# Moving the first steps' projection, statistics and key masks in a gated attention block on eight cores

**Trace summary.** One profiled execution on the slowest core, in us unless ns is written; L12 is line 12 of the kernel. 1 busy time (PEld: TensorE's weight loads), 2 busy tenths in 40 slices (PEclk: granted clock), 3 DMA queues, 4 the chain that ended last, 5 costly groups with the idle time before them and its releaser, 6 DMA issues.

```text
span 99.8 us, 2787 instructions; the slowest of 8 cores (98.0 to 99.8 us)
## 1 busy us (share of the span) xinstructions
PE 90.6 (91%) x933; PEld 67.4 (68%) x933; DVE 74.7 (75%) x383; ACT 65.3 (65%) x149; POOL 67.0 (67%) x93
## 2 busy tenths in 40 slices
PE   5957869899999999999999999999999996999790
PEld 2325448586776779777676896888698664787680
DVE  4474688899996858999999788775886697066261
ACT  5023286799986976878978784679573996660520
POOL 7568568979624668894888697729860968922920
PEclk9997599999999999999999999999999999999999
DMA  2988994000000000000000000000010010000011
GB/s 55 154 162 264 334 358 202 9 0 0 0 3 7 0 0 3 7 0 0 3 7 0 0 0 10 0 0 0 24 35 0 0 56 0 7 3 0 0 53 53
DMA packets 3214, 4.51 MB, mean 45 GB/s; under 512 B 256, under 2 KB 2432, under 8 KB 3200
## 3 DMA queue, kind: packets, MB, share of 16 engines
q1 hardware_dynamic: 3200, 4.34, 15.3%
HBM read 3.81 MB, written 0.52 MB: 43 GB/s over the span
## 4 chain that ended last, share of the span: by engine, by line
PE 65%; DVE 19%; ACT 5%; issue 5%; DMA 3%; POOL 1%; ACTq 0%; POOLq 0%; DVEq 0%
PE psB L878 17%; DVE score L692 11%; PE psQ L1008 9%; PE psS L969 7%; PE psS L966 6%; PE psP L1047 6%; DMA xin<-in_x 3%; PE psS L1038 2%; ACT prob L514 2%; PE psQ L1038 2%; PE psP L1038 2%; PE psS L1062 2%; PE psB L913 2%; PE psP L878 1%; DVE score L704 1%
## 5 line engine op out<-in xcount | busy, mean ns | idle before, releaser
L692 DVE CUSTOM_DVE_ANT_0 score<-psS,relA 128x128 f32<-128x128 f32 (+1 forms) x128 | 36.9, 352 | 9.1 <-PE psS L969 9.1
L344 POOL TENSOR_TENSOR score<-negmax,score 128x256 f32<-128x256 f32 (+2 forms) x34 | 26.1, 789 | 16.2 <-DVE negmax L692 16.2
L514 ACT ACTIVATE prob<-psB 128x512 f32<-128x512 f32 x48 | 27.0, 594 | 11.4 <-PE psB L878 11.0
L878 PE MATMUL psB<-cst,score 128*128 128x128 f32 x192 | 28.0, 280 | 1.3 <-ACT prob L514 0.9
L878 PEld LDWEIGHTS psB<-cst,score 128*128 128x128 f32 x192 | 20.7, 141 | 9.5 <-issue 5.6
L506 ACT ACTIVATE score<-score,negmax 128x128 f32<-128x128 f32 (+1 forms) x54 | 20.9, 452 | 2.8 <-DVE negmax L692 2.8
L1008 PE MATMUL psQ<-prob,vst 128*32 128x256 f32 (+1 forms) x256 | 12.1, 329 | 0.0
L969 PE MATMUL psS<-kM,qT 32*128 32x256 f32 x128 | 11.4, 397 | 0.0
L966 PE MATMUL psS<-kM,qT 32*128 32x128 f32 x128 | 10.1, 332 | 1.4 <-DVE score L704 0.7
L692 DVE DVE_READ_ACCUMULATOR2_ANT negmax<- 128x1 f32 x128 | 10.4, 82 | 0.0
L1008 PEld LDWEIGHTS psQ<-prob,vst 128*32 128x32 f32 x256 | 7.2, 109 | 4.1 <-issue 1.3
(11 more groups left out here) (129 smaller groups left out, 140.8 us busy)
## 6 DMA issues: line engine op xcount, KB each, us to landing
relA<-in_rel_qk SPq DMA_DIRECT2D x4, 512.0 KB, 9.3
cst<-in_consts SPq DMA_DIRECT2D x1, 704.0 KB, 10.0
xin<-in_x SPq DMA_DIRECT2D x4, 128.0 KB, 6.0
out<-yo SPq DMA_DIRECT2D x3, 128.0 KB, 1.9
cst<-in_consts SPq DMA_DIRECT2D x1, 256.0 KB, 8.8
cst<-in_consts SPq DMA_DIRECT2D x1, 200.5 KB, 3.9
out<-yo SPq DMA_DIRECT2D x2, 64.0 KB, 1.6
```

Source lines behind the costliest of these rows:

```text
L344: ins = nc.gpsimd.tensor_tensor(rows, top, rows, ALU.subtract)
L514: nc.scalar.activation(prob[:, g % HELD, i], bank[f"psB{i % 2}"][:], ACT.Exp).then_inc(s_prob, 1)
L692: ins = nc.vector.tensor_tensor_reduce(out=score[:, g % 2, j, keys], in0=bank[f"psS{j}"][:, keys], in1=relA[:, n % HEADS, SEQ - (t + 1) * ...
L878: return nc.tensor.transpose(dst, src, ident)
```

**Old kernel.**

- time before: 100.89 us (median of 3 runs, 100.86 to 101.02)
- profiled execution: time 101.6 us; span of its slowest core 99.8 us, of the others 98.0 to 98.4 us
- PE busy: 90.6 us, 91%
- VectorE busy: 74.7 us, 75%
- ScalarE busy: 65.3 us, 65%
- GpSimd busy: 67.0 us, 67%
- chain that ended last: PE 65%, DVE 19%, ACT 5%, issue 5%, DMA 3%, POOL 1%
- PE busy, DVE busy, 10 to 13 us: 2.21 of 3.00, 2.12 of 3.00 us; granted clock 0.60
- PE busy, DVE busy, 20 to 24 us: 3.96 of 4.00, 4.00 of 4.00 us; granted clock 1.00

**Computes.**

```python
def _L0_attn_ref(x, ...):                    # E = 128, H = 16 heads of 8, S = 256
    xn = _layernorm(x, ln1_g, ln1_b)
    q, k, v = jnp.split(xn @ in_proj_w.T + in_proj_b, 3, axis=-1)
    ...
    scores = jnp.einsum('bhqd,bhkd->bhqk', q, k) / np.sqrt(HD) + mask[None]   # causal, relative positions
    attn = jax.nn.softmax(scores, axis=-1)
    o = jnp.einsum('bhqk,bhkd->bhqd', attn, v)
    ...
    x = x + (o @ out_w.T + out_b)
    xm = _layernorm(x, ln2_g, ln2_b)
    return x + jax.nn.relu(xm @ w1.T + b1) @ w2.T + b2

def _L0_ffn_ref(x, W_r, W_k, W_v, mu_r, mu_k):
    x_prev = jnp.concatenate([zeros, x[:, :-1, :]], axis=1)
    xr = mu_r * x + (1.0 - mu_r) * x_prev
    xk = mu_k * x + (1.0 - mu_k) * x_prev
    r = jax.nn.sigmoid(xr @ W_r.T)
    return r * (jnp.square(jax.nn.relu(xk @ W_k.T)) @ W_v.T)

xn = _layernorm(x)                           # x: 32 x 256 x 128, float32
out = x + _L0_attn_ref(xn, ...) * _silu(_L0_ffn_ref(xn, ...))
```

**Modification.** Step 0: TensorE transposes the first-normed batch 1 (`turn_normed(1)`) ahead of the plainly normed batches 0 and 1, which now lie in the two halves of psP and are evicted by one ScalarE operation of 512 columns in place of two of 256; psQ holds only the first. The eviction of `turned(1)` no longer waits for the plain transposes. The statistics of batches 2 and 3 go from step 0 to step 1, and what hangs on them (power, norms, transposes and evictions) a step later as well, the transposes of batch 3 to the end of step 4 and its evictions to step 5. The differences of the mixing branch go from step 2 to step 0 on GpSimd, the bias product and `add_biases` to step 3. The masks of batch 1's keys are made in two operations, group 0 in step 2 and groups 1 to 3 in step 3.

```diff
--- before.py
+++ after.py
@@ -236,7 +236,7 @@
 
 
         XH_BANK = ["psB0", "psQ", "psP", "psP"]
-        XN0_BANK = ["psP", "psQ", "psP", "psP"]
+        XN0_BANK = ["psP", "psP", "psP", "psP"]
         QK_BANK = [None, "psQ", "psB1", "psB1"]
         V_BANK = ["psP", "psP"]
         MIX_K_BANK = ["psP", "psP"]
@@ -250,6 +250,9 @@
         LAST_MIDDLE_BANK = ["psS3", "psB1"]
         LAST_UP_BANK = [("psS0", "psS1"), ("psS2", "psB0")]
         LAST_DOWN_BANK = ["psQ", "psS3"]
+
+        def xn0_cols(b):
+            return slice(SEQ, 2 * SEQ) if b else slice(0, SEQ)
 
         def q_source(b):
             return bank["psQ" if b == 0 else QK_BANK[b]][:, 0:SEQ]
@@ -313,13 +316,12 @@
                                                   rstd[:, 0, b, t:t + 1], ALU.add, ALU.mult)
                 ins.then_inc(s_xn0[b], 1)
 
-            def keys_apart(b):
-
-                first = 0 if b else 1
+            def keys_apart(b, g0, g1):
+
                 pool.wait_ge(s_kT, b + 1)
-                shape = [128, GROUPS - first, SEQ]
-                nc.gpsimd.tensor_tensor(kM[:, b, first:GROUPS], kT[:, b].unsqueeze(1).to_broadcast(shape),
-                                        cst[:, C_MASK + first:C_MASK + GROUPS].unsqueeze(2).to_broadcast(shape),
+                shape = [128, g1 - g0, SEQ]
+                nc.gpsimd.tensor_tensor(kM[:, b, g0:g1], kT[:, b].unsqueeze(1).to_broadcast(shape),
+                                        cst[:, C_MASK + g0:C_MASK + g1].unsqueeze(2).to_broadcast(shape),
                                         ALU.mult).then_inc(s_km, 1)
 
             def differences(p):
@@ -403,10 +405,10 @@
             power(1, 2, 2)
             norm0(1)
             pool.wait_ge(s_cqk, 16)
-            keys_apart(0)
+            keys_apart(0, 1, GROUPS)
             for s in range(ALL_GROUPS):
                 if s in (6, 10):
-                    keys_apart(s // GROUPS + 1)
+                    keys_apart(s // GROUPS + 1, 0, GROUPS)
                 if s in (7, 11):
                     power2(s // GROUPS - 1)
                     norm2(s // GROUPS - 1)
@@ -416,13 +418,15 @@
                     less_max(s, 0, 1, s_less01)
                     less_max(s, 3, 4, s_last3)
                 if s == 0:
+                    differences(0)
+                if s == 1:
                     power(2, BATCHES, 3)
-                if s == 1:
+                if s == 2:
+                    keys_apart(1, 0, 1)
                     norm0(2)
+                if s == 3:
                     norm0(3)
-                if s == 2:
-                    differences(0)
-                    keys_apart(1)
+                    keys_apart(1, 1, GROUPS)
                 if s == 5:
                     square(0)
                 if s == 7:
@@ -452,7 +456,7 @@
             def turned(b):
 
                 act.wait_ge(s_xhps, b + 1)
-                if b:
+                if b >= 2:
                     act.wait_ge(s_xn0ps, b + 1)
                 nc.scalar.activation(xn1T[:, b], bank[XH_BANK[b]][:, 0:SEQ], ACT.Identity, scale=col(C_G1),
                                      bias=col(C_L1)).then_inc(s_xn1T, 1)
@@ -462,6 +466,12 @@
                 act.wait_ge(s_xn0ps, b + 1)
                 nc.scalar.activation(xn0T[:, b, 1:SEQ + 1], bank[XN0_BANK[b]][:, SEQ:2 * SEQ],
                                      ACT.Copy).then_inc(s_xn0T, 1)
+
+            def turned0_first():
+                act.wait_ge(s_fill, 2)
+                act.wait_ge(s_xn0ps, 2)
+                nc.scalar.activation(xn0T[:, 0:2, 1:SEQ + 1], bank["psP"][:].rearrange("p (b n) -> p b n", b=2),
+                                     ACT.Copy).then_inc(s_xn0T, 2)
 
             def queries(b):
                 act.wait_ge(s_qps, b + 1)
@@ -543,13 +553,11 @@
             for s in range(ALL_GROUPS):
                 g = s - TURN_LAG
                 if s == 0:
-                    turned0(0)
                     turned(1)
-                    turned0(1)
-                if s == 4:
+                    turned0_first()
+                if s == 5:
                     turned(3)
                     turned0(3)
-                if s == 5:
                     tanh_r(0)
                 if s == 6:
                     queries(2)
@@ -809,21 +817,20 @@
                     gate_down(0)
                 if s == 13:
                     gate_down(1)
-                if s == 0:
+                if s == 1:
                     for b in range(2, BATCHES):
                         token_stats(b)
                     for b in range(2, BATCHES):
                         token_means(b)
                     norm_args(2, BATCHES)
-                if s == 1:
+                if s == 2:
                     dve.wait_ge(s_rstd, 4)
                     norm1(2)
-                if s == 2:
-                    add_biases()
-                    norm1(3)
                 if s == 3:
                     mix(0, xkT, C_MK, s_xk, s_kps)
+                    norm1(3)
                     mix(0, xrT, C_MR, s_xr, s_rps)
+                    add_biases()
                 if s == 6:
                     product(0)
                 if s == 8:
@@ -897,10 +904,10 @@
                 ins.then_inc(s_xhps, 1)
 
             def turn_normed0(b):
-                ps = bank[XN0_BANK[b]] if b else claim(XN0_BANK[b], (s_xn0T, 1))
+                ps = bank[XN0_BANK[b]] if b else claim(XN0_BANK[b], (s_xn0T, 2))
                 pe.wait_ge(s_xn0[b], 1)
                 for t in range(TT):
-                    ins = turn(ps[:, SEQ + t * TILE:SEQ + (t + 1) * TILE], xn0[:, b, t])
+                    ins = turn(ps[:, xn0_cols(b)][:, t * TILE:(t + 1) * TILE], xn0[:, b, t])
                 ins.then_inc(s_xn0ps, 1)
 
             def project_qk(b):
@@ -951,7 +958,9 @@
                 b, grp = g // GROUPS, g % GROUPS
                 if b and grp == 0:
                     pe.wait_ge(s_q, b + 1)
-                    pe.wait_ge(s_km, b + 1)
+                    pe.wait_ge(s_km, b + 1 if b == 1 else b + 2)
+                if g == GROUPS + 1:
+                    pe.wait_ge(s_km, 3)
                 if g == 0:
                     pe.wait_ge(s_q, 1)
                     pe.wait_ge(s_first, 1)
@@ -1089,15 +1098,12 @@
                     weigh_values((s - 3) // 2)
                     turn_scores(s - TURN_LAG, 2)
                 if s == 0:
+                    turn_normed(1)
                     turn_normed0(0)
-                    turn_normed(1)
                     turn_normed0(1)
                     project_qk(1)
                 if s == 1:
                     project_v(0)
-                if s in (2, 3):
-                    turn_normed(s)
-                    turn_normed0(s)
                 if s == 4:
                     mix_k(0)
                 if s == 5:
@@ -1112,10 +1118,13 @@
                     mix_k(1)
                 if s == 1 or s % 2 == 0 and s:
                     turn_scores(s - TURN_LAG, 2)
-                if s == 2:
+                if s == 3:
                     weigh_bias()
                 if s == 4:
                     mix_r(0)
+                if s in (3, 4):
+                    turn_normed(s - 1)
+                    turn_normed0(s - 1)
                 if s == 5:
                     project_qk(2)
                 if s == 6:
```

**After the run.** New time over old: 1.0211, so slower.

The changed kernel takes 103.44 us (median of five runs, 102.67 to 104.09 us). Measured on the same chip, the ratio to the kernel before is 1.0211, with a 95% interval of 1.0146 to 1.0276: slower, clear of the noise, by about 2% (the medians of 103.44 and 100.89 us are 2.5% apart). The forecast was 100.6 us, and its range ended at 101.3 us.

What follows compares the result with a forecast made beforehand. VectorE and TensorE bound the kernel in turn to about 31 us, then mostly TensorE. Step 4's row maxima 0 to 0.7 us earlier, against batch 3's transposes, left 0.3 us: 100.89 - 0.3 = 100.6 us, 8 in 10 between 99.9 and 101.3 us.

Steps and rivals of the forecast that it cites:

- its worst case: Steps 3 to 5: masks hold up the norm, TensorE reaches step 5's scores about 0.4 us later, giving 101.3 us.
- TensorE's wait before batch 1's projection, put at 1.04 us, goes: Step 0: TensorE no longer waits 1.04 us for ScalarE to evict the plain transposes before batch 1's projection.
- Step 1's row maxima come 1.0 us earlier: Step 1: projection, scores and first row maximum come about 1.0 us earlier, near 14.35 in place of 15.35 us.
- The statistics between steps 1 and 2 cost part of it, so that step 2 starts 0.35 us earlier: Steps 1 to 2: 1.5 us of VectorE statistics where it had waited 0.42 us; step 2 starts about 0.35 us earlier.
- Step 2 saves 0.7 us, as its norm is no longer held up: Step 2 loses VectorE's second norm, one operation of which took 1077 ns against a median of 344; 0.7 us saved.
- Step 3 gets about 1.0 us of work back, and the norm may meet the masks: Step 3: VectorE regains norm and bias sum, about 1.0 us; the 0.7 us saving holds only where norm misses GpSimd's masks.
- Batch 3's transposes at the end of step 4 take part of the gain on TensorE: End of step 4: about 0.8 us of TensorE transposes, where it had waited only 0.21 us for VectorE, take part of the gain.
- What moves in these steps is kept to the end: After about 31 us TensorE has hardly a gap, so what the early steps gain or lose lasts to the end.

**Why the prediction was wrong.**

The main cause of the loss is a collision of GpSimd and VectorE in step 3. The split put the masks of head groups 1 to 3 into step 3 on GpSimd, where VectorE makes the two mixes. The second mix started 0.05 us after the masks and took 1.96 us where it takes 0.74 us alone, and VectorE's list is what step 4 waits for. On core 4, which ran at full clock in both kernels, this is 1.22 us of the 1.8 us by which its span grew.

With the masks held back until that mix was done, and nothing else altered, the stretch from step 3 to step 4 fell from 6.49 to 5.27 us (4.82 us in the kernel before), and the times were 101.86 and 102.15 us against 102.67 to 104.09 us for the changed kernel and 100.89 us for the kernel before. With the split of the masks alone in the kernel before, the stretch rose from 4.82 to 5.70 us; there the division of the heads was held up instead.

That is the step of the prediction that failed: for step 3 it had counted about 1.0 us of added VectorE work and, where the norm met the masks, a saving of 0.7 us that would not come. It had put nothing on the mixes, and its worst case ended at 101.3 us. The runs show a new wait of 1.22 us in its place.

The Trainium skill, page "SBUF — State Buffer", section "Who interferes with whom", says that a VectorE instruction with two SBUF inputs, or in a 2-port mode, contends with GpSimd (one with two SBUF inputs only where GpSimd's instruction reads SBUF) for a port pair that whoever issues first holds for the whole instruction. For the masks the traces agree: the second mix lost 1.22 us when 1.42 us of the masks remained, the division 1.18 us when 1.32 us remained, and in the other direction, on core 0, the masks began during the first mix and took 1.90 us in place of 1.47. For GpSimd's norm they don't, and there the measurement decides: on core 4 the first mix began while that norm ran and took 0.78 us, hardly more than its 0.74, while the norm took 1.52 us for two operations against 0.89 us a step earlier. In both traces `row_max`, which reads PSUM and one SBUF tile, keeps its 0.42 us beside GpSimd, as that section has it for at most one SBUF input.

**TensorE's wait before batch 1's projection, put at 1.04 us, goes: right.** On core 4 the projection began at 10.91 us in place of 11.72.

**Step 1's row maxima come 1.0 us earlier: wrong, and this was a separate failing step.** On core 4 step 0 to 1 took 3.78 us against 3.80. The first row maximum of step 1 waited 1.47 us for the transfer of head group 1's positions. I had read the slowest core alone, whose granted clock was low there (0.60 from 10 to 13 us) and whose row named TensorE; cores 0 to 3 of the same profile named the transfer. With it issued ahead of three other loads the stretch was 3.21 or 3.22 us on every core and the time 101.80 us, of whose gain a part is the clock. So in the changed kernel VectorE stood idle where the kernel before had made its statistics, and the projection's gain was hidden. That gain is 0.58 us at full clock (3.80 against 3.22), not 1.0: in the kernel before, VectorE did not wait for step 1 on core 4 but was busy with the statistics until 0.08 us before it.

**The statistics between steps 1 and 2 cost part of it, so that step 2 starts 0.35 us earlier: right in kind, but the sum does not come out.** The terms given (1.0 us earlier, 1.5 us of statistics, 0.42 us of wait gone) put step 2 at 0.08 us later. Left out was VectorE's norm of batch 2 (0.59 us), which goes from step 1 to step 2. Measured, 1.40 us of statistics stood in place of that norm and a wait of 0.43 us, and the stretch grew from 4.00 to 4.28 us on core 4, from 3.90 to 4.28 or 4.29 us on cores 0, 2 and 3. As step 1 came no earlier, step 2 started 0.17 us later on core 4 (17.99 in place of 17.82 us).

**Step 2 saves 0.7 us, as its norm is no longer held up: wrong.** Step 2 to 3 stayed at 3.90 us on core 4. The norm of batch 2, put in its place, took 1.75 us for two operations. The first began while one subtraction of the maxima (from 19.70 us) was ending and ended only behind the next, which began 0.06 us after it; the second began during the masks of group 0, a part of the same split. This is read from the trace alone:

```profile
20.27 1.04 POOL L346 TENSOR_TENSOR score<-negmax,score 128x512 f32<-128x512 f32 x1
...
20.21 1.17 DVE L658 TENSOR_SCALAR xh<-xin,mv,rstd 128x128 f32<-128x128 f32 x1
...
21.31 0.65 DVE L658 TENSOR_SCALAR xh<-xin,mv,rstd 128x128 f32<-128x128 f32 x1
...
21.26 0.62 POOL L323 TENSOR_TENSOR kM<-kT,cst 128x256 f32<-128x256 f32 x1
```

**Step 3 gets about 1.0 us of work back, and the norm may meet the masks: half right.** With the collision removed the added work costs 0.45 us (5.27 against 4.82). By the starts of VectorE's operations on core 4, the norm adds 0.51 us, the bias sum 0.21 us and the first mix 0.03 us, less 0.30 us since the division of the heads took 0.29 us in place of 0.59. The collision was named as a chance, but for the norm only, and was weighed as a saving that might not come. It is a new loss of 1.22 us. I had seen only the norm held up in the kernel before, because neither the mixes nor the division had GpSimd's masks beside them; the division's 0.59 us, beside GpSimd's subtraction, was a smaller sign of the same.

**Batch 3's transposes at the end of step 4 take part of the gain on TensorE: wrong, they cost nothing that can be seen.** Step 4 to 5 took 3.85 us against 3.86, and step 5 to 6 5.88 us against 5.87.

**What moves in these steps is kept to the end: right.** All later steps agree within 0.02 us.

For core 4 the account is 0.28 + 1.67 us from the two stretches, less 0.09 us from an earlier start (9.93 against 10.02 us) and 0.02 us from step 0 to 1, together 1.84 us, against 1.8 us in the span. On the slowest core the loss is larger: it started its first row maximum at 11.83 us in place of 10.88, after a stretch in which TensorE's granted clock was low (from 8 to 12 us 0.50 on core 7, the lower of its two levels, 1.2 GHz, against 0.62 there in the kernel before and 1.00 on core 4 in both). Why the start and the clock in it differ between cores and runs stays open.

**What to carry to other kernels.**

Before an operation of GpSimd is moved, list what VectorE runs in the new place, and look at each operation that reads two SBUF operands or is a plain tensor-scalar on SBUF. Beside a tensor-tensor operation of GpSimd, whichever engine was second lost most of what remained of the other's operation (1.22 of 1.42 us, 1.18 of 1.32 us), so a long GpSimd operation is dear beside a short one of VectorE on the critical path. Putting it behind the last such operation of the step, with a semaphore, cost at most 0.03 us here, as GpSimd had idle time there. And before a dependence is counted as a gain, look at what comes next in the same wait on several cores: the slowest core may name TensorE where the others name a transfer.

**What the hardware showed that I had not expected.**

The lengthening follows what GpSimd is in the middle of, not the size of VectorE's operation: the division of the heads, 128x128, took 0.29, 0.59 or 1.47 us, by what GpSimd had begun before it. A norm of 128x128 took 0.34 us or 1.17 us, the latter although GpSimd's longer subtraction began 0.06 us after it, as an earlier one was ending; why VectorE did not go first there stays open. And GpSimd's own norm hardly held a mix of VectorE up (0.78 against 0.74 us). And one wait for a transfer spread the cores: step 0 to 1 took 3.78 to 4.94 us over the eight cores with it, and 3.21 to 3.22 us without. Not all of that spread comes with the change: with the loads in the same order and the masks' split alone in the kernel before, the six cores at full clock had 3.63 to 4.63 us.
